# A one-core decoder layer: the load of the second pair's second stack is issued ahead of the stores of the last pair's split parts

**Profile.** The page is one execution under the profiler, slowest core; times in us unless marked ns, Lnnn a source line. Parts: engine busy times, 40 slices in busy tenths (PEclk is TensorE's granted clock), DMA queues, the critical chain, the costliest instruction groups (busy, mean ns, idle before and its releaser), DMA issues.

```text
span 255.6 us, 6401 instructions
## 1 busy us (share of the span) xinstructions
PE 198.8 (78%) x2340; PEld 151.8 (59%) x2341; DVE 190.6 (75%) x532; ACT 157.1 (61%) x319; POOL 112.0 (44%) x151
## 2 busy tenths in 40 slices
PE   0697442744758669768798896999999898999995
PEld 0263132534546457557555752478988797888884
DVE  6868899995799999997757389673786943656554
ACT  2499989992999999785256221565555549332320
POOL 9730365673446654447126018002367744734000
PEclk9999955555897775665579868899999999999999
DMA  4305674884068149400000400000000000100001
GB/s 116 94 1 133 155 188 128 223 210 107 9 220 255 32 109 348 132 3 0 3 1 3 167 1 0 0 3 0 0 3 1 1 3 0 41 1 3 0 3 42
DMA packets 28396, 17.49 MB, mean 68 GB/s; under 512 B 11588, under 2 KB 26444, under 8 KB 28108
## 3 DMA queue, kind: packets, MB, share of 16 engines
q1 hardware_dynamic: 28364, 17.08, 23.8%
HBM read 12.09 MB, written 4.98 MB: 67 GB/s over the span
## 4 chain that ended last, share of the span: by engine, by line
PE 52%; DVE 21%; issue 13%; ACT 12%; DMA 1%; DVEq 0%; ACTq 0%
PE P L1352 36%; PE PO L1352 12%; PE PM L1352 4%; DVE dist_mem L1018 3%; DVE xn L951 2%; DVE dist L1071 2%; DVE nm L1030 1%; ACT dist_mem L795 1%; DMA x_sb<-x 1%; ACT split_mem L718 1%; DVE dist_mem L1036 1%; DVE wgu L977 1%; ACT sqn L784 1%; DVE split_mem L1130 1%; DVE dist_mem L1011 1%
## 5 line engine op out<-in xcount | busy, mean ns | idle before, releaser
L1313 DVE SCALAR_TENSOR_TENSOR dist_mem<-P,gub,dist_mem 128x512 f32<-128x512 f32 x32 | 23.8, 749 | 24.8 <-ACT dist_mem L873 24.5
L873 ACT ACTIVATE dist_mem<-P,gub 128x512 f32<-128x512 f32 x32 | 21.9, 689 | 30.9 <-PE P L1352 30.9
L607 POOL TENSOR_SCALAR m_gt<-dist_mem 128x640 uint8<-128x640 f32 x16 | 29.0, 1814 | 6.0 <-issue 4.0
L1352 PEld LDWEIGHTS PO<-proj_mem,dist_mem 128*128 128x128 f32 x244 | 29.4, 192 | 1.2 <-DVE ctx_sb L1331 0.2
L1352 PE MATMUL PO<-proj_mem,dist_mem 128*128 128x128 f32 x244 | 30.0, 276 | 0.0
L1352 PE MATMUL P<-cf,dist 128*128 128x128 f32 x80 | 22.9, 369 | 6.5 <-ACT shift L801 6.5
L596 POOL TENSOR_TENSOR dist<-dist,cf 128x128 f32<-128x128 f32 x16 | 7.3, 457 | 46.6 <-DVE dist L1071 46.6
L1352 PE MATMUL P<-xhi,whi 128*128 128x512 f32 x64 | 26.5, 415 | 1.1 <-DVE dist_mem L1313 1.1
L1352 PE MATMUL P<-xhi,wlo 128*128 128x512 f32 x64 | 25.1, 392 | 0.0
L1352 PE MATMUL P<-xlo,whi 128*128 128x512 f32 x64 | 25.0, 391 | 0.0
L1352 PEld LDWEIGHTS P<-cf,dist 128*128 128x128 f32 x80 | 14.9, 186 | 12.1 <-ACT shift L801 9.5
(11 more groups left out here) (255 smaller groups left out, 530.2 us busy)
## 6 DMA issues: line engine op xcount, KB each, us to landing
q_split<-split_mem SPq DMA_DIRECT2D x16, 128.0 KB, 2.5
k_split<-split_mem SPq DMA_DIRECT2D x4, 512.0 KB, 3.7
stq<-q_split SPq DMA_DIRECT2D x16, 128.0 KB
stk<-k_split SPq DMA_DIRECT2D x16, 128.0 KB
split_mem<-no_rows SPq DMA_DIRECT2D x1, 1024.0 KB, 5.0
wgu<-gate_w SPq DMA_DIRECT2D x1, 1024.0 KB, 5.9
wgu<-up_w SPq DMA_DIRECT2D x1, 1024.0 KB, 10.0
dist<-no_rows SPq DMA_DIRECT2D x1, 1024.0 KB, 5.0
```

The lines of the kernel that those rows point to most:

```text
L607: pool.tensor_scalar(m_gt[:, g.k % 2, :], e2[:, g.k % 2, :], 4.0 - ATT_EPS, None, ALU.is_gt).then_inc(sm["gt_done"], 1)
L873: A(sil[:, f, :], (P1, P2)[f][:, 0, :], ACT.Silu, bias=gub[:, 0, one:one + 1]).then_inc(sm["sil_done"], 1)
L1313: V.scalar_tensor_tensor(hT[:, z % 2 * 2 + f, :], (P1, P2)[f][:, 1, :], gub[:, 1, one:one + 1], sil[:, f, :], ALU.add, ALU.mult).then_inc( ...
L1352: return nc.tensor.matmul(out_, lhsT, rhs, start=start, stop=stop, **more)
```

**Old kernel.**

| | us |
|---|---|
| median of 3 runs | 255.01 (254.7 to 256.24) |
| profiled execution, its own time | 257.45 |
| its span in the trace | 255.6 |
| mean granted TensorE clock | 0.833 |

**Reference program.**

```python
qn = sum(q * q, -1); kn = sum(k * k, -1)
diff_sq = maximum(qn[..., :, None] - 2.0 * (q @ k.T) + kn[..., None, :], 0.0)
ed = sqrt(diff_sq + EPS); ns = qn[..., :, None] + kn[..., None, :]
dist = where(ed < 0.1, dist_taylor, where(ed > 2.0, dist_asymp, dist_standard))
attn = softmax(where(causal, -beta * dist, -inf)); o = attn @ v
x = x + o @ Wo.T            # then x + xattn(layernorm(x), ctx), then x + ffn(layernorm(x))
```

**Modification.** Before, SyncE issues the stores of pairs 2 and 3 one after the other, then the load of stack 1 of pair 1, then waits for both pairs' stores, and loads pair 2. After, the load of stack 1 of pair 1 stands between the stores of pair 2 and those of pair 3; the loads of pair 2 wait for pair 2's stores only, and the wait for pair 3's stores stands behind them. The transfers, their sizes and all instructions of the other engines stay.

```diff
             next_stack(1, 0)
-            for n in range(2, NP):
-                store_q(n, stored[n])
-                store_kn(n, stored[n], stored[n])
+            store_q(2, stored[2])
+            store_kn(2, stored[2], stored[2])
             next_stack(1, 1)
-            for n in range(2, NP):
-                sp.wait_ge(stored[n], 96)
+            store_q(3, stored[3])
+            store_kn(3, stored[3], stored[3])
+            sp.wait_ge(stored[2], 96)
             for k in range(2):
                 next_stack(2, k)
+            sp.wait_ge(stored[3], 96)
             sp.dma_start(xblk_mem[0], no_rows.to_broadcast([128, CB * XH * S])).then_inc(sm["xblk_zero"], 16)
```

**Forecast.** No engine was taken as the limit throughout; DVE paces the attention loop, idling 4.43 us at TensorE's 5.45 us stall. Gain 4.4 us, push-back and moved wait costing nothing: 255.01 - 4.4 = 250.6 us, range 248.8 to 253.2.

**Effect.** Change in run time: -1.2%.

The changed kernel took 252.59 us (median of 4 runs, 252.4 to 252.72) beside 255.62 us for the kernel before (4 runs, 254.7 to 256.54): a ratio of 0.9881 with a 95% interval of 0.9837 to 0.9924, so 3.0 us faster, between 1.9 and 4.2. Both kernels were timed again later: 251.37 us (6 runs, 250.6 to 253.65) beside 256.4 us (17 runs, 254.46 to 258.08), a ratio of 0.9835, 0.9782 to 0.9889: 4.2 us faster, between 2.8 and 5.6. A run more than 1.5% above the fastest of its kernel counts as slow and stays out of the ratios. The ratio is not exactly the quotient of the medians (those of the second comparison lie 5.0 us apart); gains in us are worked out from the ratio. The two measurements agree within their intervals, and the forecast of 4.4 lies above the first interval by 0.2 and inside the second. The spans of the two first profiles differ by 255.6 - 250.9 = 4.7 us.

What follows compares the result with a forecast made beforehand.

Steps and rivals of the forecast that it cites:

- The landing: When pair 1's stack 1 load is ready for d2 of unit 6: forecast 55.5 us, where d2 started at 60.42.
- The estimate from the bytes: Load of (1, 1): pair 3's stores ahead of it, 1,088 KB at 227 GB/s, are 4.9 us, so ready at 55.5.
- The one from SyncE: Load of (1, 1): issue from 47.65 ends at 51.6 to 53.4, plus 2.1 to 2.2 us, ready at 53.7 to 55.6.
- DVE's idle time: DVE's waits at unit 6, 3.12 + 1.31 us, set the gain: 4.4 us if d2 starts by 56.0.
- The cover of the load of (2, 0): Load pushed back, needed by d2 of unit 8: ready between 61.5 and 65.0 against 64.9, costing at most 0.1 us.
- the slow issues: SyncE's q stores at 3.61 us for 1.91, load at 5.75 for 3.91; without them load (2, 0) is 3.5 us sooner.
- The moved wait: SyncE's wait for pair 3's stores, put behind pair 2's loads, guards only the zeroing and context loads: cost 0.
- B: Rival: load of (1, 1) comes less early, stores ahead draining at 349 GB/s; lands 57.2, gain 3.2, 251.8 us; chance 0.10.
- C: Rival: the pushed-back load stalls d2 of unit 8, 1.3 us late; gain 3.1, 251.9 us; chance 0.09.
- D: Rival: nothing happens, 255.0 us, the load still queued behind pair 2 and served no earlier; chance 0.08.
- A: Rival: TensorE's whole stall before d2 of unit 6 counts, 5.4 us, giving 249.6 us; chance 0.08.
- E: Rival: TensorE's clock falls to half at 131 to 141 us, costing 6.4 us, slower at 257.0 us; chance 0.05.

Runs made afterwards that it cites:

- the last experiment: Changed kernel with the load of (1, 1) issued ahead of pair 2's stores as well; 252.21 us beside 256.4 for the kernel before, ratio 0.9822.

**Why the prediction was right.**

- **The landing.** 55.5 was forecast; in the first profile d2 of unit 6 waits for the load and starts at 55.64. In the second it starts at 54.98 without a wait, so there the load had landed by then, how long before isn't known. The estimate from the bytes holds roughly under a test made for it (206 to 285 GB/s against the 227 used). The one from SyncE agreed at its upper end: the load's issue was as slow as before the change, 5.63 us from 48.03 to 53.66. Its last term, 2.1 us from the last issue to the matmul, was 1.98 here and between 1.94 and 2.96 in the other profiles with a wait, so that it came out within 0.2 us is in part luck. The landing of 57.8 that the prediction set beside its own, by the fit in the Trainium skill, DMA: Bandwidth & Descriptors, Anatomy of one DMA, is out by the 55.64; the page's heading gives that fit for transfers issued by GpSimd, and these are issued by SyncE.
- **What counts is DVE's idle time, 4.4 us, and not TensorE's 5.45.** For starts of d2 from 54.98 to 55.66 the unit takes the same 4.7 us, and from 57.7 on the cost rises with the start, about one us for one. The point where it begins, forecast at 56.0, was not hit directly. Worked out as the start of d2 less the cost, it is 55.76, 55.99, 56.01, 56.15 and 56.67 in the five profiles with a stall, each time 1.9 to 2.2 us ahead of unit 5's copy on DVE. TensorE's wait is no fixed amount above the cost: 5.45, 4.66, 5.01, 2.58 and 3.10 us against 4.66, 3.86, 5.03, 1.58 and 2.90. Where n1 of unit 5 ends no earlier than that point (56.03 in the kernel with only the wait moved), the two are the same.
- **The copy of unit 6** was forecast at 62.9 and stands at 63.07 and 62.85.
- **The cover of the load of (2, 0) was called thin, and was.** Its issue ended at 62.85, as late as the upper bound said (62.93). The forecast that the slow issues might go and bring 3.5 us was too bright: the load of (1, 1) still took 5.63 us of SyncE. It stands right behind pair 2's stores; issued ahead of them, in the last experiment, it took 4.20 (45.86 to 50.06). d2 of unit 8 waits 0.26 us where no wait was forecast; the copies of units 7 and 8 stand where they do without it.
- **The moved wait** was costed at nothing, and the runs with that edit alone show no difference that can be told.
- **Sum.** 4.4 us against measured 3.0 [1.9, 4.2] and 4.2 [2.8, 5.6]. The term as such is 3.9 to 5.0 us by the three profiles with the old order (4.66 in the one whose two DVE waits add up to 4.43), and the first two profiles are 4.67 us apart at unit 13 and 4.68 at the experts. The median was forecast at 250.6 and came at 252.59, 2.0 us higher: 1.4 of it because the measured gain was the smaller 3.0, 0.6 because the kernel before was itself slower (255.62 and not 255.01). Its place inside the range is no test of the term; the profiles are. What blurs single runs is the stretch from unit 13 to the experts, 64.9 to 68.3 us long in nine profiles of the same work.
- **The rivals.** B, C and D are out by the landing, by the stores moved further back, and by the result. A is out by the earlier load. E didn't come: the stretch that I named keeps the upper level (mean grant 1.00 from 131 to 141 before, 0.97 from 126 to 136 after), and the second matmul pair of the earlier trace rows takes 1.13 us after. But elsewhere a shift of the grant goes with a change of up to 1.6 us, as follows.

The clock's share, as the windows show it. From the copy of unit 14 to that of unit 15 in the changed kernel, first profile (length, PE busy, PEclk, DMA share, GB/s):

```profile
107.25:114.53 7.28, 6.22 (x95) 0.50 0.01 2
```

and in its second profile:

```profile
107.10:112.81 5.71, 4.98 (x101) 0.80 0.01 3
```

The same program takes 7.28 us at a mean grant of 0.50 and 5.71 at 0.80. In the first profile DVE waits there for TensorE:

```profile
112.60 0.19 DVE L1093 TENSOR_TENSOR gpre<-P,gb 128x32 f32<-128x32 f32 x1 [1.23 <-PE P L1353]
...
113.58 0.31 DVE L1005 COPY o_sb<-PO 128x144 f32<-128x144 f32 x1 [0.27 <-PE PO L1353]
```

In the second it does not wait at all, and these 1.50 us are all but 0.07 of the difference. All nine profiles fit: the step takes 7.3 to 7.4 us at a grant of 0.50 (both profiles of the kernel before, the first of the changed one, and the one with pair 3's stores further back), 6.28 at 0.77, and 5.7 at 0.80 or 0.81 in the other four. One step earlier, from unit 13 to unit 14, it is 7.60 to 7.67 us in all nine, and DVE waits for nothing, at 0.72 in the first profile of the changed kernel as at 0.50 in the second. So it isn't the amount of upper level that counts but whether it falls where DVE waits for TensorE. No run forced the grant one way, so what makes it fall there is open, and with it whether the order of the transfers changes how often it does: the short step of 5.7 us is in four of the six profiles with the load moved ahead and in none of the three with the old order, too few to tell. If it does, that belongs to the measured gain and was not in the forecast. This step is also only 1.6 of the 3.4 us by which the stretch to the experts varies.

**What to carry to other kernels.**

Price a stall by the idle time of the engine that paces the loop, and look for the last start that leaves this engine busy; here, an order that meets that point is as good as any earlier one. In one DMA queue, count the bytes ahead of a load at the rate that the trace shows for this stretch and these row sizes, and issue what is needed now ahead of what is needed later. In a kernel like this, whose single runs lie 3 to 4 us apart, a gain of a few us wants many runs, or profiles cut at the same events.

**What the runs showed that I had not expected.**

With the whole order of work unchanged, single runs of the kernel before lay between 254.1 and 258.1 us; the first three, within 1.6 us, gave too small a picture of that. And the step from unit 14 to unit 15 is 1.6 us shorter in the profiles in which TensorE is granted the upper level there, while the step before it, where DVE sets the pace, takes 7.6 to 7.7 us at either grant.
